# Table generation of a two-axis state-space convolution: eight equal parts in two halves of its buffers

## The chip, the cores and the metric

The kernel runs on one core of a Trainium2 chip. The metric is device time in microseconds of one execution. PE is TensorE, DVE VectorE, ACT ScalarE, POOL GpSimd, SP SyncE; PEld is TensorE's weight load. A line such as L841 is a line of the kernel before.

## The reference

The input x is 2 x 128 channels of 256 x 256. It is normalized over groups of four channels, each channel is convolved over both axes with its own pair of two-sided kernels of length 256 (an outer product k1[c] x k2[c], written as a product in the frequency domain), D times the normalized input is added, and the result is added to x:

```python
def _ssm_kernel(A_re, A_im, C_re, C_im, log_dt, L):
    A, C, dt = A_re + 1j * A_im, C_re + 1j * C_im, jnp.exp(log_dt)
    dtA = dt[:, None] * A
    K = C * (jnp.exp(dtA) - 1.0) / A
    vand = jnp.exp(dtA[:, :, None] * jnp.arange(L))
    return 2.0 * jnp.einsum('chn,hnl->chl', K, vand).real   # 64 modes n, 128 channels h

x = x + conv(_gn(x), ...)      # y = irfft(u_f * kf1 * kf2) + u * D
```

## The kernel before

**Main loop.** A unit is one batch and one group of four channels (64 units); a pair, which the text calls a step, is two channels of a unit, so there are 128 steps (PAIRS). Step j serves the channels of group j // 4, and a channel is used from the step that bears its number on: part of the channels 16 to 31 is needed from step 16 on. For each pair TensorE multiplies by a Toeplitz matrix of the first axis (`first_product`, L687, into z_ps) and one of the second (`second_product`, L705, into y_ps), 24 products of 128 x 256 each, in fp16 with high and low halves. The Toeplitz matrices are read from W, which SyncE loads per group from the row table v_rows in device memory. Operands go through buffers: u_sb, xh, xl of four pairs; z_ps, zh, zl of two; y_ps of one.

Around TensorE, each step has, in the written order of each engine's queue:
- ScalarE: for every fourth step `root` (square root of the variance, behind the statistics of TensorE, L665); `split(j + 3)` (u_sb L569, xh L576); `z_hi(j + 1)` (zh, L584); `deviation`; then its table pieces of step j.
- GpSimd: every fourth step `newton` (L405 to L421, waits for VectorE's reciprocal L818); `split(j + 3)` (xl L431, then t_sb L435 twice); then its table pieces.
- VectorE: `sums(j + 12)` (L810, L813); every fourth step the reciprocal; its table pieces; `z_lo(j + 1)` (zl, L827); `results(j)` (L841, two).
- TensorE: every fourth step the statistics; `first_product(j + 1)`; its table pieces; `second_product(j)`.
- SyncE: per unit, load of x eight units ahead, store of the unit before, and at fixed units the store of table rows (`store_rows`, L305) and the load of the next W (`load_w`, L302).

**Table work.** The two-sided kernels of 128 channels are made in parts while the loop runs; part 0 is made in a prologue. A part passes through a chain: angles (POOL), whole turns and fractions (DVE, L848 and L853), sines (ACT, L532), exponents (POOL), moduli (ACT, L537), products of the two (POOL), an exchange of halves (PE, L718), factors a (POOL) and b (DVE, L858), their sum (POOL), mode sums (PE, L732), rows with transpose and absolute sum (DVE, L863 and L865), scaling to high and low halves (DVE, L878 and L882) with a diagonal (L884), a y factor (PE, L738) and its scaling (DVE). POOL's angle, product and sum pieces all stand on the helper line L378. Angles to products are cut into three pieces of 8, 16 and 16 entries.

Which piece is done in which step is written out: SMALL and LARGE give offsets (L31 to L36), BEGINS the first step of a part (L26), STORED the unit of its store (L27). Parts 0 to 3 have 16 channels, 4 and 5 have 32. In SMALL the angles and the whole turns that need them stand in the same step, products one step before the exchange, the last sum one step before the mode sums. The buffers ang, osc, g_a, g_b hold one part of up to 32 channels.

Of the kernel before, what the change touches and what calls it, by code (L numbers as in the profile page):

```python
# [13 lines left out]
P = 128  # L14
# [13 lines left out]
MOST = 32  # L28
# [8 lines left out]
MODE_PARTS = (1, 2, 2, 2, 4, 4)  # L37
# [22 lines left out]
def conv_block(nc, x, D, params, coefs, out):  # L60
# [6 lines left out]
    with ctx:  # L67
# [35 lines left out]

        ang = sb("ang", [P, ENT * 2 * MOST])
        osc = sb("osc", [P, ENT * 2 * MOST])
        g_a = sb("g_a", [P, 2 * HIGH * 2 * MOST])
        g_b = sb("g_b", [P, 2 * HIGH * 2 * MOST])
# [5 lines left out]
        y_half = sb("y_half", [P, MOST])  # L113
# [39 lines left out]
        p_first = pb("p_first", [N, 14, 16], where=genq)  # L153
# [83 lines left out]
        def table(buf, c, i):  # L237
            n, (lo, hi) = PARTS[c][1], PIECES[i]
            return buf[:, lo * 2 * n:hi * 2 * n].rearrange("p (e a h) -> p e a h", a=2, h=n)

        def flat(buf, c, i):
            n, (lo, hi) = PARTS[c][1], PIECES[i]
            return buf[:, lo * 2 * n:hi * 2 * n]
# [4 lines left out]
        def of_part(rows, c, e):  # L248

            first, n = PARTS[c]  # L250
            return turned[:, rows, first:first + n].unsqueeze(1).to_broadcast([P, e, 2, n])

        def per_entry(cols, c):
            return steps[:, cols].unsqueeze(2).unsqueeze(3).to_broadcast([P, cols.stop - cols.start, 2, PARTS[c][1]])

# [19 lines left out]
        def swapped(c):  # L275
            n = PARTS[c][1]
            return gen_ps[:, 0:HIGH * 2 * n].rearrange("p (e a h) -> p e a h", e=HIGH, a=2)
# [831 lines left out]
```

## Time and profile before

| | before |
|---|---|
| median of 3 runs | 795.6 us (793.53 to 795.87) |
| profiled execution, its own time | 797.81 us |
| its span, first to last instruction | 795.8 us |
| PE busy | 721.8 us (91%) |
| POOL busy | 610.9 us (77%) |
| VectorE busy | 589.8 us (74%) |
| ScalarE busy | 540.8 us (68%) |
| moved by DMA | 170.13 MB |

A profile's times come from one execution, counted from its first instruction. Busy shares are means over stages with different limits; a wait is charged to what released it last.

### The profile page before, as it was taken

To read this page: it belongs to the slowest core of one execution; us is meant where nothing else is said; L and a number is where in the kernel's file an instruction comes from. 1 tells how busy PE (TensorE), PEld (TensorE's weight loads), DVE (VectorE), ACT (ScalarE), POOL (GpSimd) and SP (SyncE) were. 2 spreads that over 40 slices of the span, in tenths; PEclk is the share of its full clock that TensorE was granted. 3 is DMA by queue.
4 is the path that set the end of the run, shared out by engine and by line. 5 is a ranking of instruction groups with operands and counts; after the bars stand their busy time and mean duration, and the time that the engine had idled before them with its cause. 6 is when DMAs were issued, how large, how long until landed. Compare 5 with 4: busy or idle time off the path is not lost.

```text
span 795.8 us, 17371 instructions
## 1 busy us (share of the span) xinstructions
PE 721.8 (91%) x6784; PEld 624.6 (78%) x6784; DVE 589.8 (74%) x1039; ACT 540.8 (68%) x703; POOL 610.9 (77%) x756
## 2 busy tenths in 40 slices
PE   0477999899989999998999998989999999999997
PEld 0265788677877788887888787878888888888886
DVE  8778568875877698676697977667877777776444
ACT  6766766676667678976567789446766676666661
POOL 3079895887688979999688899887777777778770
PEclk9998999999989999999999999999999999999999
DMA  9354674767656867767577687568787777764443
GB/s 314 136 160 159 215 241 147 247 216 226 198 183 214 244 194 244 256 215 252 171 243 242 195 282 236 190 212 255 229 266 247 238 240 238 258 194 139 142 143 132
DMA packets 134736, 170.13 MB, mean 214 GB/s; under 512 B 2944, under 2 KB 68736, under 8 KB 134656
## 3 DMA queue, kind: packets, MB, share of 16 engines
q1 hardware_dynamic: 134656, 169.03, 66.3%
q8 instruction: 54, 0.88, 0.4%
q14 instruction: 26, 0.21, 0.1%
HBM read 101.39 MB, written 67.63 MB: 212 GB/s over the span
## 4 chain that ended last, share of the span: by engine, by line
PE 49%; POOL 25%; DVE 13%; issue 8%; ACT 3%; DMA 1%; SPq 0%; POOLq 0%; DVEq 0%; ACTq 0%
PE y_ps L705 25%; PE z_ps L687 22%; POOL xl L431 9%; POOL t_sb L435 8%; DVE t_sb L841 3%; DVE zl L827 2%; DVE bst L810 2%; POOL g_a L378 2%; POOL ang L378 2%; DVE osc L848 2%; ACT zh L584 1%; PE gen_ps L732 1%; POOL osc L378 1%; DVE v L878 1%; POOL nw L405 1%
## 5 line engine op out<-in xcount | busy, mean ns | idle before, releaser
L705 PE MATMUL y_ps<-W,zh 128*128 128x256 f16 x2048 | 355.9, 278 | 18.2 <-DVE t_sb L841 18.2
L687 PE MATMUL z_ps<-W,xh 128*128 128x256 f16 x2048 | 344.9, 273 | 4.5 <-DMA W<-v_rows 3.6
L431 POOL TENSOR_TENSOR xl<-u_sb,xh 128x1024 f16<-128x1024 f32 x128 | 273.4, 2136 | 47.1 <-ACT xh L576 47.1
L705 PE MATMUL y_ps<-W,zl 128*128 128x256 f16 x1024 | 282.5, 276 | 0.0
L827 DVE SCALAR_TENSOR_TENSOR zl<-z_ps,zh 128x512 f16<-128x512 f32 x256 | 164.5, 684 | 155.8 <-ACT zh L584 155.8
L687 PE MATMUL z_ps<-W,xl 128*128 128x256 f16 x1024 | 278.7, 272 | 0.0
L705 PEld LDWEIGHTS y_ps<-W,zh 128*128 128x128 f16 x2048 | 198.6, 98 | 53.3 <-DVE zl L827 20.6
L584 ACT ACTIVATE zh<-z_ps 128x1024 f16<-128x1024 f32 x128 | 130.0, 1016 | 159.5 <-PE z_ps L687 159.5
L687 PEld LDWEIGHTS z_ps<-W,xh 128*128 128x128 f16 x2048 | 199.1, 98 | 31.1 <-DMA W<-v_rows 4.5
L435 POOL TENSOR_SCALAR t_sb<-x_sb,t_coef 128x512 f32<-128x512 f32 x256 | 205.4, 812 | 0.0
L841 DVE SCALAR_TENSOR_TENSOR t_sb<-y_ps,y_bc,t_sb 128x512 f32<-128x512 f32 x256 | 181.1, 742 | 26.1 <-PE y_ps L705 26.1
L569 ACT ACTIVATE u_sb<-x_sb,u_coef 128x1024 f32<-128x1024 f32 x128 | 170.1, 1329 | 15.8 <-POOL u_coef L421 15.7
L810 DVE BATCH_NORM_STATS2 bst<-x_sb 128x6 f32<-128x512 f32 x248 | 157.7, 678 | 0.0
L576 ACT ACTIVATE xh<-u_sb 128x1024 f16<-128x1024 f32 x128 | 135.4, 1057 | 4.1
L705 PEld LDWEIGHTS y_ps<-W,zl 128*128 128x128 f16 x1024 | 103.3, 101 | 14.6
L687 PEld LDWEIGHTS z_ps<-W,xl 128*128 128x128 f16 x1024 | 100.7, 98 | 12.5
L405 POOL TENSOR_TENSOR nw<-r 128x2 f32<-128x2 f32 x32 | 7.1, 222 | 95.2 <-DVE r L818 95.0
L543 ACT ACTIVATE ve<-st_ps,eps_gn 128x2 f32<-128x2 f32 x32 | 8.3, 261 | 50.3 <-PE st_ps L665 48.5
L378 POOL TENSOR_TENSOR ang<-turned,steps 128x512 f32<-128x512 f32 (+2 forms) x30 | 36.3, 1220 | 0.0
L848 DVE TENSOR_SCALAR osc<-ang,phase 128x512 f32<-128x512 f32 (+2 forms) x18 | 23.3, 1306 | 9.8 <-POOL ang L378 9.8
L378 POOL TENSOR_TENSOR osc<-osc,ang 128x512 f32<-128x512 f32 (+2 forms) x15 | 21.7, 1458 | 0.0
L732 PEld LDWEIGHTS gen_ps<-g_a,osc 128*32 128x32 f32 x512 | 9.4, 156 | 15.4 <-issue 15.4
(130 smaller groups left out, 347.7 us busy)
## 6 DMA issues: line engine op xcount, KB each, us to landing
x_sb<-in_x SPq DMA_DIRECT2D x64, 1024.0 KB, 5.5
out<-t_sb SPq DMA_DIRECT2D x63, 1024.0 KB, 5.5
W<-v_rows SPq DMA_DIRECT2D x31, 1032.0 KB, 8.6
out<-t_sb SPq DMA_DIRECT2D x2, 512.0 KB, 2.8
W<-v_rows SPq DMA_DIRECT2D x4, 129.0 KB, 3.1
W<-v_rows SPq DMA_DIRECT2D x1, 516.0 KB, 5.2
c_in<-in_coefs SPq DMA_DIRECT2D x1, 256.0 KB, 2.6
v_rows<-v SPq DMA_DIRECT2D x16, 16.0 KB
```

The source lines that it names most:

```text
L378: return pool.tensor_tensor(out, a, b, op)
L431: pool.tensor_tensor(xl[:, n % 4], u_sb[:, n % 4], xh[:, n % 4], ALU.subtract).then_inc(xl_done, 1)
L435: ins = pool.tensor_scalar(t_sb[:, U % 4, c, :], x_sb[:, U % 8, c, :], t_coef[:, kk, 0, b, c:c + 1], t_coef[:, kk, 1, b, c:c + 1], ALU.mul ...
L569: act.activation(u_sb[:, n % 4], x_pair(n).rearrange("p c (s q t) -> p (c s) t q", s=2, t=2), ACT.Identity, bias=u_coef[:, kk, 1, b:b + 1] ...
L576: act.activation(xh[:, n % 4], u_sb[:, n % 4], ACT.Copy).then_inc(xh_done, 1)
L584: act.activation(zh[:, n % 2], z_ps[:, n % 2].rearrange("p i (a r t) -> p (i a) t r", a=2, t=2) [:, :, ::-1, ::-1], ACT.Copy, scale=Z_SCAL ...
L687: ins = pe.matmul(z_ps[:, n % 2, i, L * t:L * t + L], u[:, n % 4, 2 * i + s, t, :], W[:, g % 2, row + half, s:s + L], start=n_mm == 0, sto ...
L705: ins = pe.matmul(y_ps[:, i, L * s:L * s + L], z[:, n % 2, 2 * i + t, s, :], W[:, w, row + half, t:t + L], start=n_mm == 0, stop=n_mm == 5)
L810: dve.bn_stats(bst[:, q, u, c + i, :], x_sb[:, U % 8, c + i, :]).then_inc(bn_done, 1)
L827: ins = dve.scalar_tensor_tensor(zl[:, k, :, s, :], z_v[:, :, 1 - s, ::-1], Z_SCALE, zh[:, k, :, s, :], ALU.mult, ALU.subtract)
L841: dve.scalar_tensor_tensor(t_v, y_v, y_bc[:, ch + i:ch + i + 1], t_v, ALU.mult, ALU.add).then_inc(y_done, 1)
L848: dve.tensor_scalar(flat(osc, c, i), flat(ang, c, i), phase[:, 0:1], MAGIC, ALU.add, ALU.add).then_inc(g_whole, 1)
```

## The change

All parts have 16 channels, so there are eight. ang, osc, g_a and g_b become two halves, and part c uses half c % 2; what waited for the part before now waits for the one before that. Two tables of offsets replace the old ones: SECOND for part 1 (whose angles, whole turns and fractions move into the prologue) and LATER for parts 2 to 7, which begin in step 6 and every 16 steps from there. Most pieces stand two or three steps behind the piece on another engine that feeds them; one step it is for the last sine, for rows behind the mode sums, for y and for ybc. Mode sums of a part are one block instead of two or four. The scaling of rows is cut into `rows_high` and `rows_low`, a step apart. In the prologue the order on ScalarE, TensorE and VectorE is changed as shown.

```diff
-PARTS = ((0, 16), (16, 16), (32, 16), (48, 16), (64, 32), (96, 32))
-BEGINS = (None, 0, 12, 24, 34, 60)
-STORED = (None, 6, 13, 20, 29, 43)
+PART = 16
+PARTS = C // PART
-SMALL = {"ang": (0, 0, 1), "whole": (1, 1, 2), "frac": (1, 1, 2), "sine": (2, 2, 3), "expo": (2, 2, 3),
-         "mod": (4, 4, 5), "prod": (5, 5, 6), "swap": 6, "a": (6, 7), "b": (7, 7), "sum": (7, 8),
-         "mode": (9, 10), "rows": 11, "scales": 11, "y": 12, "ybc": 13}
-LARGE = {"ang": (0, 1, 2), "whole": (3, 4, 6), "frac": (3, 5, 7), "sine": (4, 6, 8), "expo": (6, 8, 10),
-         "mod": (9, 10, 11), "prod": (12, 13, 14), "swap": 13, "a": (15, 16), "b": (14, 15), "sum": (17, 17),
-         "mode": (18, 19, 20, 21), "rows": 22, "scales": 23, "y": 24, "ybc": 25}
+SECOND = {"ang": (), "whole": (), "frac": (), "sine": (0, 0, 0), "expo": (1, 1, 2),
+          "mod": (2, 3, 3), "prod": (4, 5, 5), "swap": 6, "a": (5, 6), "b": (7, 7), "sum": (8, 8),
+          "mode": 10, "rows": 11, "high": 11, "low": 12, "y": 13, "ybc": 14}
+LATER = {"ang": (0, 1, 1), "whole": (3, 4, 4), "frac": (3, 4, 5), "sine": (5, 6, 6), "expo": (5, 6, 7),
+         "mod": (8, 8, 9), "prod": (10, 11, 11), "swap": 12, "a": (12, 13), "b": (14, 14), "sum": (16, 16),
+         "mode": 18, "rows": 19, "high": 20, "low": 21, "y": 22, "ybc": 23}
+THIRD_BEGINS = 6
...
-        ang = sb("ang", [P, ENT * 2 * MOST])
-        osc = sb("osc", [P, ENT * 2 * MOST])
+        ang = sb("ang", [P, 2, ENT * 2 * PART])
+        osc = sb("osc", [P, 2, ENT * 2 * PART])
...
+            for c in range(1, PARTS):
+                at, r = (SECOND, j) if c == 1 else (LATER, j - THIRD_BEGINS - PART * (c - 2))
+                if 0 <= r <= at["ybc"]:
+                    yield c, at, r
...
-                if U in STORED:
-                    store_rows(STORED.index(U))
+                if U == 6:
+                    store_rows(1)
+                if U % 8 == 6 and U > 6 and U // 8 + 1 < PARTS:
+                    store_rows(U // 8 + 1)
...
             def angles(c, i):
-                pool.wait_ge(g_tab, 3 * c)
+                pool.wait_ge(g_tab, 3 * c - 3)
...
             newton(0)
+            pool.wait_ge(s_turned, 4)
+            for i in range(3):
+                angles(1, i)
             pool.wait_ge(s_kturn, 1)
-            pool.wait_ge(s_turn, 1)
             for n in range(3):
                 split(n)
...
             unit_mean(0)
-            unit_squares(0)
             act.wait_ge(s_first, 1)
...
-            unit_mean(1)
...
             for i in range(3):
                 sines(0, i)
+            unit_squares(0)
             for i in range(3):
                 moduli(0, i)
+            unit_mean(1)
             unit_squares(1)
...
-            deviation(0)
-            act.wait_ge(s_turn, 1)
-            turned_rows(... p_turn ...)
             act.wait_ge(s_first, 2)
             for kind in range(2):
                 rows = slice(6 + 4 * kind, 10 + 4 * kind)
-                turned_rows(rows, slice(0, 16), p_first[:, rows, :], s_firsted)
+                turned_rows(rows, slice(0, PART), p_first[:, rows, :], s_firsted)
+            deviation(0)
             root(0)
+            act.wait_ge(s_turn, 1)
+            turned_rows(... p_turn ...)
+            split(0)
             act.wait_ge(s_kturn, 1)
             turned_rows(... p_kturn ...)
-            for n in range(3):
-                split(n)
+            split(1)
             z_hi(0)
+            split(2)
             deviation(1)
...
-            mean_sum(0)
-            dev_sum(0)
             pe.wait_ge(s_ksrc, 2)
             for r in range(6, 14):
                 ins = turn_first(r)
             ins.then_inc(s_first, 1)
             exchange(0)
-            mode_sums(0, 0)
+            mean_sum(0)
+            dev_sum(0)
+            mode_sums(0)
...
             def whole_turns(c, i):
                 dve.wait_ge(g_ang, 3 * c + i + 1)
                 if c:
-                    dve.wait_ge(g_mode, modes_before(c))
+                    dve.wait_ge(g_mode, c - 1)
...
+            rows_out(0)
             root_reciprocal(0)
-            rows_out(0)
-            row_scales(0)
+            rows_high(0)
+            rows_low(0)
             for n in range(4, 8):
                 sums(n)
             y_scales(0)
+            for i in range(3):
+                whole_turns(1, i)
+            for i in range(3):
+                fractions(1, i)
             for n in range(8, 12):
                 sums(n)
             z_lo(0)
```

VectorE's part of the prologue before that is reordered too: the first two angle pieces come before the Horner chain of the coefficients, whose steps fill the gaps between the table pieces of part 0.

## Rows read from the trace of the kernel before

**Rows 1.** Span and mean granted TensorE clock.

```profile
core 0: 795.8 us, clock 0.983
```

**Rows 2.** Results line L841 in two stretches: duration, first and last start.

```profile
L841 DVE SCALAR_TENSOR_TENSOR t_sb<-y_ps,y_bc,t_sb x77: 741/742/744, 586.1 to 788.0; 128x512 f32<-128x512 f32 x77
...
L841 DVE SCALAR_TENSOR_TENSOR t_sb<-y_ps,y_bc,t_sb x175: 733/742/752, 53.4 to 581.3; 128x512 f32<-128x512 f32 x175
```

**Rows 3.** TensorE's waits, 48 us to the end: total us, times, longest.

```profile
PE y_ps L705 <- DVE t_sb L841: 18.2, 10, 5.6
PE gen_ps L732 <- POOL g_a L378: 8.9, 5, 2.4
PE gen_ps L718 <- POOL osc L378: 8.7, 5, 2.3
```

**Rows 4.** Timeline of VectorE, step 13: start, us, engine, line, tiles [idle before].

```profile
137.93 3.39 DVE L848 TENSOR_SCALAR osc<-ang,phase 128x256 f32<-128x256 f32 x2 [2.34 <-POOL ang L378]
141.24 1.01 DVE L853 SCALAR_TENSOR_TENSOR osc<-osc,ang 128x256 f32<-128x256 f32 x2
...
145.88 0.98 DVE L848 TENSOR_SCALAR osc<-ang,phase 128x512 f32<-128x512 f32 x1
```

**Rows 5.** Timeline of GpSimd in the same stretch.

```profile
138.85 2.18 POOL L431 TENSOR_TENSOR xl<-u_sb,xh 128x1024 f16<-128x1024 f32 x1
```

**Rows 6.** Timeline of TensorE in the same stretch.

```profile
144.25 0.38 PE L705 MATMUL y_ps<-W,zh 128*128 128x256 f16 x2 [3.42 <-DVE t_sb L841]
```

**Rows 7.** Timeline of GpSimd without table work.

```profile
625.93 0.19 POOL L405 TENSOR_TENSOR nw<-r 128x2 f32<-128x2 f32 x1 [3.22 <-DVE r L818]
...
628.15 2.14 POOL L431 TENSOR_TENSOR xl<-u_sb,xh 128x1024 f16<-128x1024 f32 x1
...
640.35 2.13 POOL L431 TENSOR_TENSOR xl<-u_sb,xh 128x1024 f16<-128x1024 f32 x1 [1.35 <-ACT xh L576]
```

**Rows 8.** GpSimd's table line L378 alone, 54 to 586 us: busy, count, clock, DMA.

```profile
54.00:586.00 532.00, 76.64 (x65) 0.97 0.68 218
```

**Rows 9.** Timeline of VectorE without table work, two steps.

```profile
632.69 1.29 DVE L827 SCALAR_TENSOR_TENSOR zl<-z_ps,zh 128x512 f16<-128x512 f32 x2 [1.14 <-ACT zh L584]
...
637.98 1.29 DVE L827 SCALAR_TENSOR_TENSOR zl<-z_ps,zh 128x512 f16<-128x512 f32 x2 [1.49 <-ACT zh L584]
```

**Rows 10.** Timeline of VectorE: table pieces in four places.

```profile
17.38 0.48 DVE L848 TENSOR_SCALAR osc<-ang,phase 128x512 f32<-128x512 f32 x1
...
124.18 0.65 DVE L863 STREAM_TRANSPOSE krow<-gen_ps 128x512 f32<-128x512 f32 x1
...
127.50 1.28 DVE L827 SCALAR_TENSOR_TENSOR zl<-z_ps,zh 128x512 f16<-128x512 f32 x2
...
437.02 4.12 DVE L848 TENSOR_SCALAR osc<-ang,phase 128x512 f32<-128x512 f32 x1
```

**Rows 11.** Timeline of ScalarE, steps 40 and 41.

```profile
306.44 1.01 ACT L584 ACTIVATE zh<-z_ps 128x1024 f16<-128x1024 f32 x1
...
313.25 1.00 ACT L584 ACTIVATE zh<-z_ps 128x1024 f16<-128x1024 f32 x1
```

**Rows 12.** Groups by line and form, TensorE from 48 us: busy, mean ns | idle.

```profile
L718 PE MATMUL gen_ps<-osc,swap 128*128 128x512 f32 x4 | 2.6, 740 | 3.0 <-POOL osc L378 3.0
L718 PE MATMUL gen_ps<-osc,swap 128*128 128x256 f32 x6 | 2.5, 511 | 5.7 <-POOL osc L378 5.7
```

**Rows 13.** Timeline of the start: GpSimd's first split, VectorE's first zl.

```profile
40.36 2.13 POOL L431 TENSOR_TENSOR xl<-u_sb,xh 128x1024 f16<-128x1024 f32 x1 [5.44 <-ACT xh L576]
...
47.94 1.22 DVE L827 SCALAR_TENSOR_TENSOR zl<-z_ps,zh 128x512 f16<-128x512 f32 x2
```

**Rows 14.** SyncE's issues for group 4 (timeline), and the page's W issues to landing.

```profile
130.60 2.85 SPq L311 DMA_DIRECT2D v_rows<-v  x4
...
137.06 0.38 SPq L303 DMA_DIRECT2D W<-v_rows  x1
...
W<-v_rows SPq DMA_DIRECT2D x31, 1032.0 KB, 8.6
```

More of the change, by code:

```diff
@@ L248, in of_part, with per_entry @@
         def of_part(rows, c, e):
[L250 to L254, printed above, removed]
+            return turned[:, rows, PART * c:PART * c + PART].unsqueeze(1).to_broadcast([P, e, 2, PART])
+        def per_entry(cols):
+            return steps[:, cols].unsqueeze(2).unsqueeze(3).to_broadcast([P, cols.stop - cols.start, 2, PART])
         def angle_operands(c, i):
@@ L588, in tables @@
                 for c, at, r in timetable(j):
-                    for i in range(3):
-                        if r == at["sine"][i]:
-                            sines(c, i)
-                    for i in range(3):
-                        if r == at["mod"][i]:
-                            moduli(c, i)
+                    for i in counted(at["sine"], r):
+                        sines(c, i)
+                    for i in counted(at["mod"], r):
+                        moduli(c, i)
             def turned_rows(rows, cols, src, done):
@@ L717, in exchange, with mode_sums @@
                 pe.wait_ge(g_ybc, 2 * c)
-                pe.matmul(gen_ps[:, 0:HIGH * 2 * PARTS[c][1]], swap[:, :], flat(osc, c, 0), start=True, stop=True
+                pe.matmul(gen_ps[:, 0:HIGH * 2 * PART], swap[:, :], flat(osc, c, 0), start=True, stop=True
                           ).then_inc(g_swap, 1)
-            def mode_sums(c, k):
-                half = PARTS[c][1] // 2
-                each = half // MODE_PARTS[c]
-                n = PARTS[c][1]
-                low = osc[:, HIGH * 2 * n:ENT * 2 * n].rearrange("p (e a h) -> p e a h", a=2, h=n)
+            def mode_sums(c):
+                half = PART // 2
+                low = osc[:, c % 2, HIGH * 2 * PART:].rearrange("p (e a h) -> p e a h", a=2, h=PART)
                 pe.wait_ge(g_tab, 3 * c + 3)
                 pe.wait_ge(g_sum, 2 * c + 2)
-                for h in range(each * k, each * k + each):
+                for h in range(half):
                     for q in range(STRIPS):
@@ L833, in results @@
                 dve.wait_ge(t_done, n + 1)
-                for c, (first, _) in enumerate(PARTS):
-                    if n == first:
-                        dve.wait_ge(g_ybc, 2 * c + 2)
+                if n % PART == 0:
+                    dve.wait_ge(g_ybc, 2 * (n // PART) + 2)
                 for i in range(2):
@@ L894, in y_scales @@
                 dve.wait_ge(g_ybc, 2 * c + 1)
-                dve.tensor_tensor(y_bc[:, first:first + n].rearrange("p (e h) -> p e h", e=2), half, both_axes[:, 1],
-                                  ALU.mult).then_inc(g_ybc, 1)
+                dve.tensor_tensor(y_bc[:, PART * c:PART * c + PART].rearrange("p (e h) -> p e h", e=2), half,
+                                  both_axes[:, 1], ALU.mult).then_inc(g_ybc, 1)
             def tables(j):
                 for c, at, r in timetable(j):
-                    for k in range(2):
-                        if r == at["b"][k]:
-                            part_b(c, k)
+                    for k in counted(at["b"], r):
+                        part_b(c, k)
                     if r == at["rows"]:
                         rows_out(c)
-                    if r == at["scales"]:
-                        row_scales(c)
+                    if r == at["high"]:
+                        rows_high(c)
+                    if r == at["low"]:
+                        rows_low(c)
                     if r == at["ybc"]:
                         y_scales(c)
-                    for i in range(3):
-                        if r == at["whole"][i]:
-                            whole_turns(c, i)
-                    for i in range(3):
-                        if r == at["frac"][i]:
-                            fractions(c, i)
+                    for i in counted(at["whole"], r):
+                        whole_turns(c, i)
+                    for i in counted(at["frac"], r):
+                        fractions(c, i)
             w0, w1, w2 = (wk[:, i, :] for i in range(3))
@@ L986, in _ @@
             exponent(w0, w1)
-            remainder(w0, w1, LN2_HI)
-            remainder(w0, w1, LN2_LO)
-            two_to(w2, w0)
-            rden = kw[:, 2, :]
-            dve.wait_ge(s_k, 1)
-            chain(dve.reciprocal(rden, rden))
             dve.wait_ge(s_firsted, 2)
```

139 lines of the change are left out of this document (65 added, 74 removed).

## The prediction

> **What bounds the kernel now.** I read the granted clock first, then the results line (L841, two instructions a step, so its first and last start give the time of a step), then what TensorE waited for, then single stretches of the timeline.
>
> From step 87 on no table work is left: 76 intervals of L841 take 788.0 - 586.1 = 201.9 us, 38 steps of 5.313 us [rows 2]. There TensorE has next to no waits, so it is the bound and 5.313 us its price of a step. Steps 0 to 87, under which all table work lies, take 581.3 - 53.4 = 527.9 us, 6.068 a step [rows 2]: 65.7 us more than 87 steps at 5.313. Three things fill these 65.7 us.
> - TensorE waits, 35.8 us: 18.2 for y_ps behind VectorE, 8.9 at the mode sums and 8.7 at the exchanges, both behind GpSimd [rows 3].
> - Its clock: a mean grant of 0.983 over 795.8 us is 13.5 us lost [rows 1], each stretch at the lower of its two levels (1.2 against 2.4 GHz) counting half.
> - The remainder, about 16 us, is TensorE's own table work, which stays.
>
> The waits have causes that one sees in the timeline. In step 13 VectorE waits 2.34 us for the angles that GpSimd makes in that same step, then two whole turns take 3.39 us and two fractions 1.01 [rows 4]; GpSimd's 2.18 us split runs meanwhile, and the second whole turn ends about where it does [rows 5]. TensorE then stands 3.42 us [rows 6]. Three such bursts (parts 1 to 3, longest wait 5.6, the other two 3.4) make 12.4 of the 18.2; the other seven are 5.8, 0.8 each.
>
> **The change, part by part.** The sum is made against the profiled span, 795.8.
>
> *Exchange and mode sums.* Before, they stand one step behind the GpSimd pieces that they need; now two (products in step 10 or 11, exchange in 12; sums in 16, mode sums in 18). TensorE runs the table work of a step behind the first product of the step after it, which needs GpSimd's split for that product; so GpSimd has by then reached at least the pieces of two steps back. The waits go: **-17.6**. What is late next is nothing on GpSimd, by this count: three steps of it run from 628.15 to 640.35 less 1.35 of waiting, 3.62 each [rows 7], four with the 2.22 us of the newton chain (625.93 to 628.15) 16.7 of TensorE's 21.25; 65 table pieces took 76.6 us [rows 8], 11 us for 16 channels, so 2.8 in four steps and, at 1.18 a piece, some 5.9 in the heaviest four (three products and two g_a). The idle time now is 3.22 before the chain and 1.35 before a split [rows 7], 4.6 in all; the excess of 1.3 in one of four is taken by the three steps that splits lead.
>
> *The three bursts of VectorE.* Angles now stand three steps ahead of the whole turns, so the wait for them is gone, and part 1 has its whole turns before the loop: **-12.4**. The seven small waits are taken out too, **-5.8**, and set anew below.
>
> *New bursts.* A part now takes 16 steps and the next starts 16 later, so step 3, 4 and 5 of a part (whole turns and fractions) are steps 19, 20 and 21 of the one before it (rows, high, low). Before, they never met. How much a burst may hold: in an undisturbed step VectorE idles 1.14 and 1.49 us before zl [rows 9], 1.3 as a mean; in step 13 it spent 6.66 us extra (135.59 to 142.25) [rows 4] and TensorE stood 3.42 [rows 6], so one step takes 3.2 without loss and three take 3.2 + 1.3 + 1.3 = 5.8. What it holds: rows, high and low 3.32 us (124.18 to 127.50) [rows 10]; fractions 1.0 for a short and a long one and 0.6 for the second long one (an estimate from the first pair). The whole turns are the uncertain part: a long one takes 0.48 us in the prologue and 4.12 in one place of the loop [rows 10]. Ends: 3 x 0.4 = 1.2, and 3.39 + 4.12 = 7.5. I take 3.39 + 0.98 = 4.4, the same three pieces in rows 4, as GpSimd is busy then too. The burst holds 3.3 + 1.6 + 4.4 = 9.3 and loses 3.5; GpSimd has no table piece in steps 2 to 4, so I take 3.0, with ends 0.3 and 6.6. Parts 3 to 7 make five of them; part 2 meets part 1 spread over four steps and loses about 2. **+17**, ends 2 and 40. The wider spread of rows over three steps is what keeps this from being worse, as a step with all of 3.32 would use the whole 3.2 alone.
>
> One rule speaks against bringing whole turns and scalings close together. The second whole turn of the short pair in [rows 4] ends where GpSimd's split does [rows 5]. The Trainium skill, SBUF — State Buffer, section "Who interferes with whom", says that VectorE's tensor-scalar in its two-port modes and any GpSimd instruction exclude each other for the whole instruction, whoever started first. By that rule a whole turn loses at most the rest of one GpSimd instruction; the 4.12 us row [rows 10], longer than any split by 2 us, does not fit. By the rule the upper end of a burst's whole turns would be 1.2 + 3 x 2.14 = 7.6 us instead of 7.5, and what it would do to the time at its worst is rival 2.
>
> *ScalarE.* Per part it switches functions for sines (steps 5 and 6), for the roots (every fourth step, one of them step 6) and for moduli (step 8). Step 6 has root, deviation, a switch and two sines. The nearest rows are steps 40 and 41 of before, which have the same with one double-width sine: zh comes at 306.44 and then at 313.25, 6.81 us on, 1.5 more than a step [rows 11], and TensorE lost one of the 0.8 us waits. Six parts: **+5**; ends 0 (the burst before it has already paid) and 9.
>
> *TensorE itself.* Six half-width and four double-width products now make the exchanges in 2.5 and 2.6 us [rows 12], 5.1 for five parts; seven half-width ones cost 7 x 2.5 / 3 = 5.8. Two more y factors are one product each, bounded by nothing and by an exchange (0.83), 0.4 taken for each. The mode sums stay 448 products. **+1.5**.
>
> *The prologue.* Angles of part 1 go on GpSimd between the newton chain and split 0. There it idles 5.44 us before xl [rows 13], and three angles cost some 3.5 us at 1.18 a piece, so they hide there; without that cover they would add to the start. On VectorE the three whole turns and three fractions come ahead of sums 8 to 11, behind which zl of step 0 waits: 47.94 now [rows 13], and VectorE has no idle time before it. They cost 1.2 + 1.6 = 2.8 us undisturbed and 4.4 + 1.6 = 6 as in step 13. The reordering of ScalarE and TensorE (K rows copied before the deviation; statistics behind the exchange) brings the rows forward by something no row prices; I take 1 us, between 0 and 2. Net **+3** (ends 1 and 6), as the second product of step 0 starts right behind zl.
>
> *W of group 4.* Low of part 1 moves from step 11 to 12, and SyncE waits for it in its queue, with the row stores, W of group 4, the next x load and the next result store behind it. Store to W issue is 130.60 to 137.06, and W lands 8.6 later [rows 14]: 15.1 us, against three steps of 5.3 = 15.9. **+0.5**, ends 0 and 4.
>
> *Clock.* All 13.5 go and come back with the new waits. Before, 36 us of waits came with 13.5; in proportion some 22 us would come with 8. The single waits are shorter than the 3.4 and 5.6 ones, so I take less: **+6**, ends 1 and 12.
>
> Sum: 795.8 - 17.6 - 12.4 - 5.8 - 13.5 + 17 + 5 + 1.5 + 3 + 0.5 + 6 = 779.5. The profiled run took 797.81, 2.0 over its span; the median shown, 795.6, is 0.2 under the span. So a span of 779.5 stands for a median of about 779.5.
>
> **The rivals.**
> 1. *The bursts run nearly free.* If the whole turns meet GpSimd while it waits (it idles 4.6 us of 21.25), a burst loses 0.3 to 1 us: +5 instead of 17, clock 2 instead of 6: 763.5. For it: 0.48 for a whole turn alone. Against: all pieces in rows 4 were stretched.
> 2. *The bursts decide, and it gets slower.* Place: VectorE, steps 3 to 5 of parts 3 to 7. A burst has six tensor-scalars of some size (three whole turns, two scalings, the diagonal). If each loses half a split, 1.07 us, it holds 6.1 + 6.4 = 12.5 and loses 6.7: 5 x 6.7 + 4.5 = 38, clock 10: 804.5. It decides from a loss of about 5.4 per burst on, with clock 8. For it: 4.12 us for one whole turn. Against: in the row of before the scalings and the diagonal fit into 3.32 us with all else of rows, high and low [rows 10]. In this case the rule of the Trainium skill cited above, SBUF — State Buffer, "Who interferes with whom", would hold for every piece of the burst; the trace bears that out for some pieces only.
> 3. *GpSimd becomes the bound.* Two steps' distance do not help if it falls behind in the heavy four steps. It would lose the 1.3 and about as much by VectorE's stretching of its splits, 2.5 per part, 7 x 2.5 = 17.5: 797, no change. Against: 4.6 us idle in each four steps, and a lead of three splits.
> 4. *The change doesn't do what it says*: the waits at exchange and mode sums stay in part because GpSimd's pieces of a step run after that step's split: half of 17.6: 788.3.
>
> **How the numbers follow.** Forecast (770 to 789, rival 4 in it) 0.55; rival 1 0.17; rival 2 0.16; rival 3 0.12. The likeliest gives 779.5. The range reaches from rival 1's time to just short of rival 2's: 762 to 800. About 0.3% is what a measurement of this kernel can tell from no change, 793.2 to 798. Faster: the forecast, rival 1 and a little of rival 3: 0.74; same: most of rival 3, 0.09; slower: rival 2 and the tail of 3: 0.17.
>
> **What would show it.** In the profile after, TensorE's waits behind GpSimd at exchanges and mode sums should be under 2 us in all; no VectorE wait for angles should be left in the loop. The waits for y_ps should sum to 15 to 28 us and come 16 steps apart, in steps 9 to 12, 25 to 27, 41 to 43 and so on, each behind a stretch of whole turns, rows and scalings. The mean clock should be 0.99 or more. zl of step 0 should be later than 47.94, and the second product of step 2 earlier than before. Wrong would be: whole turns short everywhere (rival 1), over 6 us a burst (rival 2), or TensorE waiting for xl (rival 3).

## The result and the profile after

The median after is 753.8 us (753.38 to 753.95, 4 runs) against 795.24 (793.53 to 795.87, 4 runs) before: a ratio of 0.9481, interval 0.9465 to 0.9498. The forecast was 779.5 with 762 to 800: the direction came true, the time lies below the range. The profiled execution took 753.67, its span 751.9.

The clock of after, as in [rows 1], and the results line over the first 110 steps, as in [rows 2] (duration, first and last start):

```profile
core 0: 751.9 us, clock 0.997
```

```profile
L829 DVE SCALAR_TENSOR_TENSOR t_sb<-y_ps,y_bc,t_sb x221: 732/741/752, 53.7 to 659.1; 128x512 f32<-128x512 f32 x111
```

110 steps take 659.1 - 53.7 = 605.4 us, 5.504 each. Before, 110 steps were 527.9 + 23 x 5.313 = 650.1 [rows 2]. The span fell by 43.9, so the loop gives all of it, and the start costs the difference.

TensorE's waits of after, 48 us to the end of the loop, as in [rows 3] (total us, times, longest), and its table work by line and form (busy, mean ns | idle), as in [rows 12]:

```profile
PE y_ps L696 <- DVE t_sb L829: 4.6, 8, 1.3
```

```profile
L721 PE MATMUL gen_ps<-g_a,osc 128*32 128x16 f32 x448 | 7.7, 209 | 0.0
L709 PE MATMUL gen_ps<-osc,swap 128*128 128x256 f32 x14 | 4.2, 379 | 0.0
L727 PE MATMUL gen_ps<-l_diag,ones 128*128 128x128 f32 x14 | 2.7, 274 | 0.0
```

No wait is left at the mode sums (L721) and the exchanges (L709). Of 18.2 us of waits for y_ps, 4.6 are left: 1.3 at the burst of part 2, 2.3 in step 8 of parts 3 to 7, and 1.1 in step 2 and in the last step. At the start there is one more, 2.0 us for xl ahead of the first product of step 1, which stands in the costliest groups of the page:

```profile
L678 PE MATMUL z_ps<-W,xh 128*128 128x256 f16 x2048 | 345.9, 274 | 2.6 <-POOL xl L423 2.0
```

The burst of part 4, steps 41 to 43, on VectorE of after (start, us, line, [idle before]); it answers to [rows 4]:

```profile
277.86 0.65 DVE L851 STREAM_TRANSPOSE krow<-gen_ps 128x512 f32<-128x512 f32 x1
278.55 0.69 DVE L853 TENSOR_REDUCE l<-krow 128x1 f32<-128x512 f32 x1
279.15 0.45 DVE L836 TENSOR_SCALAR osc<-ang,phase 128x256 f32<-128x256 f32 x1
279.64 0.88 DVE L841 SCALAR_TENSOR_TENSOR osc<-osc,ang 128x256 f32<-128x256 f32 x1
280.44 1.27 DVE L816 SCALAR_TENSOR_TENSOR zl<-z_ps,zh 128x512 f16<-128x512 f32 x2
...
284.51 0.62 DVE L867 TENSOR_SCALAR v<-krow,rl 128x256 f16<-128x256 f32 x2
285.05 1.23 DVE L836 TENSOR_SCALAR osc<-ang,phase 128x512 f32<-128x512 f32 x2
286.19 0.68 DVE L841 SCALAR_TENSOR_TENSOR osc<-osc,ang 128x512 f32<-128x512 f32 x1
286.80 1.28 DVE L816 SCALAR_TENSOR_TENSOR zl<-z_ps,zh 128x512 f16<-128x512 f32 x2
```

GpSimd of after in the same steps:

```profile
277.32 2.13 POOL L423 TENSOR_TENSOR xl<-u_sb,xh 128x1024 f16<-128x1024 f32 x1
279.44 1.72 POOL L427 TENSOR_SCALAR t_sb<-x_sb,t_coef 128x512 f32<-128x512 f32 x2
281.77 2.13 POOL L423 TENSOR_TENSOR xl<-u_sb,xh 128x1024 f16<-128x1024 f32 x1 [0.61 <-ACT xh L565]
283.89 1.72 POOL L427 TENSOR_SCALAR t_sb<-x_sb,t_coef 128x512 f32<-128x512 f32 x2
287.05 2.13 POOL L423 TENSOR_TENSOR xl<-u_sb,xh 128x1024 f16<-128x1024 f32 x1 [1.45 <-ACT xh L565]
```

The whole turns take 0.45 + 1.23 = 1.7 us, where the forecast took 4.4. The split xl of 277.32 ends at 279.45, 0.3 behind the start of the short whole turn; the next one ends at 283.90, ahead of the scaling (284.51) and of the two long whole turns (285.05), and GpSimd then waits 1.45 for ScalarE. No table piece of VectorE loses a whole split here. The same rows repeat in parts 3 to 7 at a distance of 87.9 us; the short whole turn takes 0.45 to 0.46 in all five. Part 2, which meets part 1, shows the other case in the same kernel: its short whole turn starts at 100.78, 0.3 behind the start of a split (100.50), and takes 2.0.

**A correction to the text ahead of the result.** It says that in SMALL the angles and their whole turns stand in the same step. By the offsets quoted there they are one step apart (0, 0, 1 against 1, 1, 2). VectorE waited all the same, because GpSimd came to the angles of one step when VectorE was at its table work of the next.

### The profile page after: what moved, and what is told of

Its sections match the earlier page's. It is cut to its first block, busy times and chain, and to the rows that moved or that the text cites. A ratio compares the mean times of both kernels' runs of the same rounds, so it can differ in the third digit from the quotient of the medians.

```text
span 751.9 us, 17506 instructions
## 1 busy us (share of the span) xinstructions
PE 712.0 (95%) x6792; PEld 621.1 (83%) x6792; DVE 586.0 (78%) x1077; ACT 554.7 (74%) x724; POOL 608.9 (81%) x782
## 4 chain that ended last, share of the span: by engine, by line
PE 74%; ACT 8%; DVE 6%; POOL 5%; issue 5%; DMA 1%; SPq 0%; ACTq 0%; POOLq 0%; DVEq 0%
PE y_ps L696 37%; PE z_ps L678 35%; ACT u_sb L558 2%; POOL xl L423 2%; ACT zh L573 2%; POOL t_sb L427 1%; DVE t_sb L829 1%; DVE zl L816 1%; ACT osc L521 1%; PE gen_ps L721 1%; POOL ang L370 1%; ACT L521 1%; ACT u_sb L496 1%; DMA W<-v_rows 0%; PE st_ps L656 0%
## 5 line engine op out<-in xcount | busy, mean ns | idle before, releaser
L696 PE MATMUL y_ps<-W,zh 128*128 128x256 f16 x2048 | 345.5, 273 | 5.0 <-DVE t_sb L829 4.6
L696 PE MATMUL y_ps<-W,zl 128*128 128x256 f16 x1024 | 277.5, 271 | 0.0
L696 PEld LDWEIGHTS y_ps<-W,zh 128*128 128x128 f16 x2048 | 195.1, 96 | 37.0 <-DVE zl L816 5.9
L427 POOL TENSOR_SCALAR t_sb<-x_sb,t_coef 128x512 f32<-128x512 f32 x256 | 200.0, 791 | 0.0
L696 PEld LDWEIGHTS y_ps<-W,zl 128*128 128x128 f16 x1024 | 101.7, 99 | 12.7
L370 POOL TENSOR_TENSOR ang<-turned,steps 128x512 f32<-128x512 f32 (+1 forms) x42 | 37.6, 904 | 0.0
L370 POOL TENSOR_TENSOR osc<-osc,ang 128x512 f32<-128x512 f32 (+1 forms) x21 | 22.6, 1092 | 0.0
```

The costliest lines, as they stand in the source:

```text
L370: return pool.tensor_tensor(out, a, b, op)
L427: ins = pool.tensor_scalar(t_sb[:, U % 4, c, :], x_sb[:, U % 8, c, :], t_coef[:, kk, 0, b, c:c + 1], t_coef[:, kk, 1, b, c:c + 1], ALU.mul ...
L696: ins = pe.matmul(y_ps[:, i, L * s:L * s + L], z[:, n % 2, 2 * i + t, s, :], W[:, w, row + half, t:t + L], start=n_mm == 0, stop=n_mm == 5)
```

## Experiments

All edits are to the kernel after; the ratios are to the kernel before. The first eight part the change and its places; what they showed gave the theory that pool_ahead, whole_334, dve_more_10 and late_sines test. A line of three dots marks what a diff leaves out.

**old_offsets**: eight equal parts with two buffer halves, but every part by the distances of SMALL, part 1 in the loop, parts 16 steps apart.

```diff
-LATER = {"ang": (0, 1, 1), "whole": (3, 4, 4), "frac": (3, 4, 5), "sine": (5, 6, 6), "expo": (5, 6, 7),
-         "mod": (8, 8, 9), "prod": (10, 11, 11), "swap": 12, "a": (12, 13), "b": (14, 14), "sum": (16, 16),
-         "mode": 18, "rows": 19, "high": 20, "low": 21, "y": 22, "ybc": 23}
+SECOND = {"ang": (0, 0, 1), "whole": (1, 1, 2), "frac": (1, 1, 2), "sine": (2, 2, 3), "expo": (2, 2, 3),
+          "mod": (4, 4, 5), "prod": (5, 5, 6), "swap": 6, "a": (6, 7), "b": (7, 7), "sum": (7, 8),
+          "mode": 9, "rows": 11, "high": 11, "low": 11, "y": 12, "ybc": 13}
+LATER = SECOND
-THIRD_BEGINS = 6
+THIRD_BEGINS = 16
...
-            for i in range(3):
-                angles(1, i)
...
-            for i in range(3):
-                whole_turns(1, i)
-            for i in range(3):
-                fractions(1, i)
```

> Equal parts, but by the old offsets of a 16-channel part (chain of 14 steps, whole turns one step behind the angles, exchange and mode sums one step behind their GpSimd pieces, rows and both scalings in one step), part 1 in the loop, one part begun every 16 steps and none overlapping another. Distance theory: per part the three waits of before return (3.4 at the burst, 1.9, 1.6) with their clock dips of about 1.6: 7 x 8.5 = 60 less what is left now: 795 to 810 us. Rival (equal parts with a pause between them are what helped): 760 to 775 us.

Measured 804.9 us (800.62 to 807.72), ratio 1.0107, 1.0038 to 1.0175. TensorE's waits:

```profile
PE y_ps L692 <- DVE t_sb L825: 18.8, 13, 5.6
PE gen_ps L705 <- POOL osc L368: 13.3, 7, 1.9
PE gen_ps L717 <- POOL g_a L368: 10.8, 7, 1.6
```

All waits of [rows 3] are back, now with seven exchanges and seven mode sums (1.9 and 1.5 each) in place of five. Equal parts and halved buffers by themselves gain nothing; the distances and the start in the prologue, which this kernel does not part, carry the whole gain.

**loop_second**: only part 1 goes back into the loop, by the old distances (exchange 7, mode sums 10).

```diff
+SECOND = {"ang": (0, 0, 1), "whole": (1, 1, 2), "frac": (1, 1, 2), "sine": (2, 2, 3), "expo": (2, 2, 3),
+          "mod": (4, 4, 5), "prod": (5, 5, 6), "swap": 7, "a": (6, 7), "b": (8, 8), "sum": (8, 9),
+          "mode": 10, "rows": 11, "high": 11, "low": 12, "y": 13, "ybc": 14}
...
-            for i in range(3):
-                angles(1, i)
...
-            for i in range(3):
-                whole_turns(1, i)
-            for i in range(3):
-                fractions(1, i)
```

> The changed kernel with part 1 begun in the loop by the old offsets (angles 0, 0, 1, whole turns 1, 1, 2; exchange in step 7) instead of in the prologue. If the prologue is what removed the 5.6 us wait of step 2, that wait and a clock dip return and the earlier first zl gives 2 us back: 757 to 762 us. If the start is set by other things: 752 to 755 us.

Measured 766.9 (766.48 to 767.85), ratio 0.9639, 0.9599 to 0.9679. TensorE's waits:

```profile
PE y_ps L694 <- DVE t_sb L827: 7.4, 8, 4.1
PE gen_ps L719 <- POOL g_a L370: 4.8, 1, 4.8
PE z_ps L676 <- POOL xl L423: 1.9, 1, 1.9
```

The prologue start, with the places that part 1 gets by it, is worth 13.1 us, more than was expected: 8.9 stand in two places, one burst of the kind of [rows 4] (4.1) and one wait at mode sums (4.8), which no expectation named.

**near_pe**: exchange and mode sums one step nearer to GpSimd's pieces.

```diff
... (both in LATER)
-"swap": 12
+"swap": 11
...
-"mode": 18
+"mode": 17
```

> The changed kernel with the exchange of parts 2 to 7 in step 11 instead of 12 and the mode sums in step 17 instead of 18, so one step behind their GpSimd pieces as before. Distance theory (the prediction's): the waits of 1.9 us at an exchange and of 1.6 to 2.3 us at the mode sums come back in each of six parts, 6 x 3.5 = 21 us and some clock: 773 to 780 us. Rival, from the trace of the changed kernel (products of the first piece done at 323.05, exchange at 327.21, which would be about 321.9 a step earlier; sums done at 352.57, mode sums a step earlier about 353): GpSimd is less far behind now, so only 1.1 us per exchange returns: about 760 us.

Measured 764.5 (764.46 to 764.67), ratio 0.9606, 0.9574 to 0.9639. TensorE's waits:

```profile
PE y_ps L696 <- DVE t_sb L829: 8.1, 12, 1.3
PE gen_ps L709 <- POOL osc L370: 6.3, 6, 1.1
```

At a distance of one step each of six exchanges waits 1.0 to 1.1 us, as the rival expected and not the 1.9 of before; the mode sums at the same distance do not wait here (why not, no run asks). The 6.3 are not all: 3.5 more come back as waits for y_ps, since the burst now stands elsewhere against GpSimd: the short whole turn takes 1.03 to 1.04 in parts 3 to 7, in place of 0.45.

**near_dve**: angles one step ahead of the whole turns, in place of three.

```diff
... (in LATER)
-"ang": (0, 1, 1), "whole": (3, 4, 4), "frac": (3, 4, 5)
+"ang": (2, 2, 3), "whole": (3, 3, 4), "frac": (3, 3, 4)
```

> The changed kernel with angles of parts 2 to 7 in steps 2, 2, 3 and whole turns and fractions in steps 3, 3, 4, the old relation of these pieces. Wait theory: VectorE waits only if the angles are late; by the trace GpSimd would have the first two done at about 279.0 where the first whole turn is due at 279.15, so under 0.5 us a part: 754 to 757 us. Contention theory: the next split then runs from about 279.0 to 281.1, beside the whole turns; they take 3.4 us instead of 1.2, as in step 13 of the kernel before, and a burst loses 2 to 4 us: 766 to 778 us with a clock below 0.997.

Measured 781.24 (777.47 to 782.66), ratio 0.9809, 0.9766 to 0.9852: 27 us lost, the most of any single step. VectorE and GpSimd of this kernel:

```profile
289.68 2.44 DVE L836 TENSOR_SCALAR osc<-ang,phase 128x256 f32<-128x256 f32 x2
...
298.22 0.83 DVE L836 TENSOR_SCALAR osc<-ang,phase 128x512 f32<-128x512 f32 x1
299.09 2.49 DVE L841 SCALAR_TENSOR_TENSOR osc<-osc,ang 128x512 f32<-128x512 f32 x1
```

```profile
287.86 1.61 POOL L370 TENSOR_TENSOR ang<-turned,steps 128x256 f32<-128x256 f32 x2
289.43 2.13 POOL L423 TENSOR_TENSOR xl<-u_sb,xh 128x1024 f16<-128x1024 f32 x1
...
298.75 2.29 POOL L423 TENSOR_TENSOR xl<-u_sb,xh 128x1024 f16<-128x1024 f32 x1
```

VectorE does not wait for the angles at all: they are done at 289.47. But the split that stands behind them in GpSimd's queue starts at 289.43, 0.25 us ahead of the whole turns, and the first of these, 2.04 of the 2.44 us, lasts until it is over (291.56). The fraction at 299.09 ends at 301.58, 0.54 behind the split that ends at 301.04. So what an angle piece near the whole turns costs is not the wait for it, but the split that it pushes into VectorE's table stretch.

**begin5** and **begin4**: all later parts begin one or two steps earlier.

```diff
-THIRD_BEGINS = 6
+THIRD_BEGINS = 5   # begin4: 4
```

> The changed kernel with parts 2 to 7 begun one step earlier (5, 21, 37 and so on): root and newton chain in steps 3, 7, 11 and 15 of a part, again no switch between the steps with sines. Switch theory: 749 to 752 us. Phase theory: GpSimd waits for the reciprocal in step 3 and its four splits then follow without a gap through steps 4 and 5, so whole turns are stretched: 757 to 768 us.

> The changed kernel with parts 2 to 7 begun two steps earlier (4, 20, 36 and so on), so the root falls in steps 4 and 8 of a part and no function switch lies between the two steps with sines; newton chain in steps 0, 4, 8, 12 of a part. If ScalarE's switches cause the 0.6 us per part at step 8 (5.91 against 5.28), it goes: 749 to 751 us. If the phase of GpSimd's idle time against the whole turns decides, the chain in step 4 meets the two whole turns there and a burst loses 1 to 3 us: 758 to 770 us.

Measured 758.11 (758.02 to 758.61), ratio 0.9516, 0.9475 to 0.9556, and 773.14 (772.04 to 776.71), ratio 0.9711, 0.9662 to 0.9759. First begin5, VectorE's high rows and GpSimd's split, then begin4, the diagonal and the split (timelines of either engine):

```profile
279.78 2.45 DVE L867 TENSOR_SCALAR v<-krow,rl 128x256 f16<-128x256 f32 x2
```

```profile
279.68 2.13 POOL L423 TENSOR_TENSOR xl<-u_sb,xh 128x1024 f16<-128x1024 f32 x1
```

```profile
285.75 2.15 DVE L875 TENSOR_SCALAR l_diag<-ident,l 128x128 f32<-128x128 f32 x1
```

```profile
285.52 2.29 POOL L423 TENSOR_TENSOR xl<-u_sb,xh 128x1024 f16<-128x1024 f32 x1
```

After needs 0.62 and 0.28 for these two pieces. Each of the two kernels has one such meeting a part, 1.8 to 1.9 us, and TensorE then waits 1.6 (begin5) and 2.1 us (begin4) in each of parts 3 to 7. In begin5 the second product starts 1.8 later by it than behind an undisturbed first product; in after it starts 0.4 later at the burst and 0.6 in step 8 of the part, and neither is left in begin5, so a part loses 0.8. Begin4 also lost clock (0.993). So it is not the whole turns in particular: a scaling and the diagonal, which are tensor-scalars too, lose a split in the same way. It is not every VectorE piece either: in the rows of after the transpose of 277.86 and the sum of 278.55 run beside the split of 277.32 and take 0.65 and 0.69.

**pool_busy** and **pool_ahead**: the same extra GpSimd work, behind or ahead of the split of its step.

```diff
...
+                if any(c > 1 and r in (3, 4, 5) for c, at, r in timetable(j)):   # pool_ahead
...
+                    tt(junk[:, :, :], d_wide, d_wide, ALU.mult)
...
                 split(j + SPLIT_LEAD)
                 tables(j)   # pool_busy: the same product here, behind each part's pieces
```

> The changed kernel with one extra GpSimd product of 128 x 1024 on constants (about 2 us) behind its table pieces in steps 3, 4 and 5 of parts 2 to 7, where GpSimd now idles 7.4 us in four steps; the result is unused. Contention theory: the two whole turns of step 4, 1.23 us together now, find GpSimd busy and take 2 to 3.5 us, fractions 1.1 instead of 0.68; a burst loses 1 to 3 us: 760 to 770 us. Rival (the bursts are cheap because VectorE has more slack than counted): under 2 us more, 754 to 756 us.

> The same extra GpSimd product of 128x1024 elements as in pool_busy, in the same steps 3, 4 and 5 of parts 2 to 7 (its result is not used), but ahead of that step's split and not behind the table pieces. Theory (a VectorE instruction on two buffers of its own kind runs only when the GpSimd instruction under way has ended, so the place of GpSimd's split in VectorE's step decides): the splits come about 2 to 3 us later and fall on the whole turns, fractions and high rows. The short fraction of step 3 should end only behind the split (1.2 us late), high rows and whole turns of step 4 some 3.4 us late in all; about 3.4 us per part more than in pool_busy, six parts 20 us: 783, range 770 to 790. Rival (it is the sum of GpSimd's work that counts, not its place): as pool_busy, 763 within 2.

Measured 763.11 (762.29 to 765.48), ratio 0.9593, 0.9557 to 0.963, and 773.57 (773.08 to 774.51), ratio 0.9717, 0.9685 to 0.9749. The short whole turn of step 3 and the split beside it, first pool_busy, then pool_ahead:

```profile
285.47 0.46 DVE L844 TENSOR_SCALAR osc<-ang,phase 128x256 f32<-128x256 f32 x1
```

```profile
283.65 2.13 POOL L425 TENSOR_TENSOR xl<-u_sb,xh 128x1024 f16<-128x1024 f32 x1
```

```profile
288.44 2.31 DVE L844 TENSOR_SCALAR osc<-ang,phase 128x256 f32<-128x256 f32 x1
```

```profile
288.47 2.14 POOL L425 TENSOR_TENSOR xl<-u_sb,xh 128x1024 f16<-128x1024 f32 x1
```

The work is equal, and 10.5 us lie between them, so the rival (the sum of GpSimd's work counts) falls. The size was overrated, 783 against 773.6: I had put the scaling and the long whole turns under the next split too, and they missed it (1.23 us for the pair in both kernels). What differs in a part is the one whole turn, 2.31 - 0.46 = 1.85 us; five parts of it are 9.3, and the rest is part 2. Against after, pool_busy loses 9.3: 5.3 in part 2, and 0.8 in each later part, where GpSimd instructions that were over in after now stand beside VectorE's pieces: the end of a split beside the high rows (1.01 in place of 0.62) and a t_sb beside the fractions (1.09 in place of 0.68).

**whole_334**: near_dve's places for whole turns and fractions, with the angles left three steps ahead.

```diff
... (in LATER)
-"whole": (3, 4, 4), "frac": (3, 4, 5)
+"whole": (3, 3, 4), "frac": (3, 3, 4)
```

> Whole turns and fractions of parts 2 to 7 in steps 3, 3, 4 (as in near_dve), angles left in steps 0, 1, 1 (as in the kernel after). It parts the two edits of near_dve, which took 781.2. Theory (angles right ahead push GpSimd's split into VectorE's table stretch): without them GpSimd stands as in the kernel after; step 3 of a part holds some 3.9 us of VectorE, 0.7 over what it can take, steps 4 and 5 together about 1.1 over; 1.2 us per part more than the kernel after loses now, six parts 7 us: 761, range 756 to 766. Rival (two whole turns beside the row transpose are too much for one step, whatever GpSimd does): near 781.

Measured 756.14 (754.87 to 758.26), ratio 0.9499, 0.9468 to 0.9531. VectorE:

```profile
281.80 0.85 DVE L836 TENSOR_SCALAR osc<-ang,phase 128x256 f32<-128x256 f32 x2
282.58 1.43 DVE L841 SCALAR_TENSOR_TENSOR osc<-osc,ang 128x256 f32<-128x256 f32 x2
...
288.54 0.48 DVE L836 TENSOR_SCALAR osc<-ang,phase 128x512 f32<-128x512 f32 x1
289.05 0.69 DVE L841 SCALAR_TENSOR_TENSOR osc<-osc,ang 128x512 f32<-128x512 f32 x1
```

The rival (two whole turns beside the transpose are too much for a step) falls: 2.3 of near_dve's 27 us are left without the near angles. The same four rows took 2.44, 1.43, 0.83 and 2.49 there: 7.2 against 3.45, 3.7 us a part. Five parts make 18.7; the clock, 0.989 against 0.995, makes 780.6 x 0.011 - 755.4 x 0.005 = 4.8; together 23.5 of the 25.1 between the two.

**dve_more_4** and **dve_more_10**: 1.27 us more on VectorE in each of parts 2 to 7, in the burst or in a quiet step.

```diff
+                if j > 6 and any(c > 1 and r == 4 for c, at, r in timetable(j)):   # dve_more_10: r == 10
+                    for i in range(2):
+                        dve.bn_stats(junk[:, i, :], x_sb[:, (j + STAT_LEAD) // 2 % 8, i, :])
                 z_lo(j + 1)
```

> The changed kernel with two extra statistics instructions on VectorE (1.27 us, result unused) behind its table pieces in step 4 of parts 2 to 7. If a burst already fills VectorE's slack, as its 0.2 to 0.4 us of TensorE waits say, each loses 1.0 to 1.3 us more: 760 to 763 us. If there is slack left: 754 to 756 us.

> The two extra VectorE instructions of dve_more_4 (1.27 us, result not used) in step 10 of parts 2 to 7 in place of step 4. In step 10 VectorE has no table piece and idles about 1.3 us before zl. Theory (VectorE's work costs time only where a burst has used up its idle time): 754, within 1. Rival (each us of VectorE in the loop costs, wherever it stands): as dve_more_4, 761.

Measured 761.01 (760.83 to 761.14), ratio 0.9551, 0.951 to 0.9591, and 754.11 (753.85 to 754.42), ratio 0.9471, 0.9446 to 0.9497. In the burst the six additions cost 7.2 us, 1.2 each, nearly their full 1.27; in step 10 they cost 0.3 in all. So the burst of after fills VectorE's idle time to the brim, and of the two places tried a microsecond of VectorE is one of the kernel there alone.

**late_sines**: all sines in one step, right ahead of the moduli, for fewer function switches of ScalarE.

```diff
... (in LATER)
-"sine": (5, 6, 6)
+"sine": (7, 7, 7)
```

> All three sines of parts 2 to 7 in step 7 of the part in place of steps 5, 6 and 6, right ahead of the moduli of step 8. One function switch (1.28 us) per part falls away, and none is left beside the root of step 6. Theory: the wait of about 0.43 and the longer step 8 (5.91 against 5.3) go; step 7 holds 1.28 + 1.84 us more than ScalarE's 1.94 idle allow, 1.2, which VectorE's 1.3 before zl covers. Six parts of 0.5: 750.8, range 749.5 to 752. Rival (the lateness only moves from step 8 to steps 7 and 8 and is paid there): 753.5 to 756.

Measured 752.72 (752.45 to 752.74), ratio 0.9453, 0.9428 to 0.9478: 1.1 us below after and 1.4 below dve_more_10 of the same chip, and no run of either reaches it. It is the fastest kernel here, by a third of what was expected. By the trace it saves two function loads a part and not the one expected: the root of step 6 needs none any more, so that 25 are left in all, of 37 in after. ScalarE has one load and all its sines in step 45 now, and TensorE has no wait in step 46. What took the rest back, on VectorE and GpSimd in the next burst:

```profile
279.33 1.18 DVE L836 TENSOR_SCALAR osc<-ang,phase 128x256 f32<-128x256 f32 x1
```

```profile
278.23 2.13 POOL L423 TENSOR_TENSOR xl<-u_sb,xh 128x1024 f16<-128x1024 f32 x1
```

The split comes 0.9 us later than in after (278.23 against 277.32), and the short whole turn now loses 0.7 to it. TensorE waits 0.42 for y_ps in step 43; in after it was 0.46 in step 46.

## Why the prediction was wrong, point by point

The terms, as forecast and as measured (us; the second column from the rows above):

| term | forecast | measured | from |
|---|---|---|---|
| waits at exchanges and mode sums | -17.6 | -17.6 | no such wait after |
| waits for y_ps, bursts and ScalarE (-12.4 - 5.8 + 17 + 5) | +3.8 | -13.6 | 18.2 to 4.6 |
| clock (-13.5 + 6) | -7.5 | -13.5 | no fall inside the loop |
| TensorE's table work | +1.5 | -2.0 | 16.6 [rows 12; mode sums 9.6, y factors 1.9 in the same view] to 14.6 |
| start | +3 | +0.9 | first results of the loop, 52.8 to 53.7 |
| W of group 4 | +0.5 | 0 | no wait for it |
| sum | -16.3 | -45.8 | measured -43.9 |

The terms overshoot by 1.9. At least 0.8 of it is counted twice: two of the five exchanges of before ran in part at the lower clock level (2.6 us for the two, against 1.8 for their like at the upper one) and so stand in the clock's row and in TensorE's. The rest is not placed. The mean clock of after, 0.997, comes from stretches ahead of the first results (47.9 to 51.3) and behind 751 us; late_sines had the upper level through the start and its first results at 53.96 us, not earlier, so no time is put down to them.

**Exchange and mode sums: right in the size, and in the mechanism for the exchanges.** Two steps of distance take their wait away, and near_pe shows that one step would leave 1.1 us at each. For the mode sums, 8.9 of the 17.6, it is not shown that the distance did it: near_pe has no wait there at one step either.

**The new bursts: the term that failed**, +17 against 3.4: 0.4 in each of parts 3 to 7, which only the starts of TensorE's second products show and the list of waits does not, and 1.4 in part 2. The step is "The whole turns are the uncertain part ... I take 3.39 + 0.98 = 4.4, the same three pieces in rows 4, as GpSimd is busy then too." It treats a duration of [rows 4] as a property of the piece under a busy GpSimd. It is a property of the place: in after the same three pieces take 1.7 us. In those rows the whole turns start when the angles on GpSimd are done, so right as the next angle piece and then the split begin, which costs them most: 3.39 is what was left of one angle piece and a whole split. The change removes just that coupling, so the old durations could not be carried over. Busy is not the point either: in pool_busy GpSimd has no idle time in the burst, and the whole turns still take 0.46 and 1.23. By the traces of after the burst is 2.58 + 2.65 + 1.86 = 7.1 us (from the first table piece of steps 41, 42 and 43 to zl), of 9.3 forecast. VectorE takes 6.7 of it, where the forecast allowed 5.8: TensorE's second product comes 0.4 late over steps 43 and 44, against 3.0 forecast. That the excess passes on one to one is right by dve_more_4.

**Rival 1 (bursts nearly free)** named the outcome: short whole turns are what the trace shows in parts 3 to 7. Its reason, that they meet GpSimd while it waits, is right only in part: the first of the two long ones runs beside a t_sb, and in pool_busy the two are as short without any idle time. Its chance was set too low at 0.17 against rows of whole turns that nearly all came from one place. Its 763.5 is still 10 too high, as it kept the other terms. **Rival 2** needed every piece to lose half a split; the runs show that a piece loses a split by its place: in parts 3 to 7 none in after, one in begin5 and begin4, two in near_dve. A meeting costs 1.8 to 2 us and not 1.07, but there are few; of the kernels with the new bursts near_dve, with 781, came nearest to this rival. **Rival 3** (GpSimd as the bound) is out: 1.45 us of idle time before a split even in the burst, and with three extra pieces a part (pool_busy) TensorE's only wait for xl in the loop is 0.4 us, once, ahead of the first of them. **Rival 4** is out with the waits at exchanges.

**The rule of the Trainium skill, SBUF — State Buffer, "Who interferes with whom"**, is that a VectorE tensor-scalar in its two-port modes and a GpSimd instruction exclude each other, and that the one which issues first holds the other off for its whole length. The traces agree, and more sharply than I used it: the first whole turn of 289.68 in near_dve starts 0.25 us behind a split and ends 0.16 behind its end. The recorded starts do not always tell which was first, as the last section shows. The forecast set the 4.12 us of [rows 10] against the rule and then took a mean burden, where [rows 4] and [rows 5] give the ends of the pieces, and a burst is priced by laying VectorE's pieces over GpSimd's instructions of the same step. The same section of the Trainium skill lets a VectorE instruction with two inputs in SBUF contend with a GpSimd instruction that reads SBUF; the fraction of 2.49 us in near_dve, against 0.69 in whole_334, agrees.

**The clock: +6 against none in the loop.** The forecast gave new waits a share of clock in proportion. The waits that are left, 1.3 us and less, drew no fall: the granted clock of after is at its upper level (2.4 GHz) from 51.3 us to 751.

**ScalarE: about right**, +5 against 0.6 us in each of five parts, 3. It goes in late_sines, where sines and loads leave step 6, and in begin5, where the sines stay in their steps and a part has four function loads in place of five; begin4, with four as well, waits 0.5 in step 10 of a part. That points to the loads and their places; which of them it is, no run parts. The wait in after, step 46:

```profile
305.94 0.38 PE L696 MATMUL y_ps<-W,zh 128*128 128x256 f16 x2 [0.46 <-DVE t_sb L829]
```

**The start: right in its sign**, zl of step 0 comes at 50.05 against 47.94 [rows 13], +2.1, of which the first results keep 0.9. Part 2 beside part 1 was given 2 us and cost the 1.4 above.

**TensorE's own work: the sign was wrong**, +1.5 against -2.0. The line of the mode sums before, from the view of [rows 12]:

```profile
L732 PE MATMUL gen_ps<-g_a,osc 128*32 128x16 f32 x448 | 9.6, 215 | 8.9 <-POOL g_a L378 8.9
```

The forecast left them at their cost, as 448 products stay 448. But they run as 7 blocks of 64 now, 1.1 us each, in place of 14 blocks of 32, 0.65 to 0.72 each, and are busy 7.7 us: -1.9. The exchanges fell too, 5.2 to 4.2: a pair of half-width products takes 0.59, where the forecast took 0.83 from [rows 12], a mean that holds a pair at the lower clock level (1.13) beside two of 0.70. The y factors rose by 0.8, as forecast.

What stays open: whether some arrangement keeps the burst free of meetings whatever the phase. The distance of the angles is safe, but the 753.8 also rests on where GpSimd's splits happen to stand. begin5 and begin4 show 4 and 19 us for a shift that changes no work, and nothing in the change fixes that place.

## What to carry to other kernels

Before you take a piece's duration from a busy stretch, lay it over the other engine's rows: if it ends a fixed time behind an instruction there, it waited, and the wait belongs to the place and not to the piece. Two steps between producer and consumer on different engines removed the wait itself here, but the producer's place also moves what stands behind it in its queue, and that can be the larger effect. Where one engine's idle time is used up in a burst and nowhere else, work on it is free outside and costs its full length inside, so move it before you shorten it.

## What the runs showed of the hardware

**For whole turns the exclusion is exact.** In the loops of the fourteen kernels 72 short whole turns (128x256) start while a GpSimd instruction has 0.25 us or more to go; all 72 end 0.15 to 0.18 us behind that instruction, whether it is a split, an angle piece or a t_sb. Of 104 long ones (128x512), 67 end 0.28 or 0.29 behind it, and 36 run through in 0.47 to 0.49: they stand directly behind another VectorE piece, and it is the GpSimd instruction that ends 0.47 or 0.48 behind them. 47 long ones with no GpSimd instruction beside them take 0.47 to 0.48. One is left over, the 4.12 us of [rows 10]. GpSimd of before, around it:

```profile
436.86 1.91 POOL L378 TENSOR_TENSOR ang<-turned,steps 128x1024 f32<-128x1024 f32 x1
438.72 2.13 POOL L431 TENSOR_TENSOR xl<-u_sb,xh 128x1024 f16<-128x1024 f32 x1
```

It started at 437.02 and ended at 441.14, 0.29 behind the split: it lost the rest of the angle piece and then the split behind it too. So a piece can lose two GpSimd instructions in a row, though of these 176 one did. Five short ones of pool_ahead do the like with less than 0.1 us of the extra product to go, as that of 288.44, which ends behind the split of 288.47. Why the split goes first then, no run tells.

**The clock and short waits.** In pool_ahead five waits of 1.74 us, one a part, drew no fall of the granted clock; in begin4 three of five of 2.1 us were followed by a stretch at the lower level (1.2 GHz).

**Repetition.** With parts 16 steps apart, a whole number of the four-step rounds of statistics, every part runs alike, so one unlucky meeting is paid in each and one lucky place gains in each.
